# Reordering the first attention of a two-layer transformer kernel: context loaded between the token halves, first cosines earlier on TensorE, roots on ScalarE, sums on GpSimd ahead of weight scaling

### What is the reference?

```python
def _L0_xattn_ref(visual_features, text_features, Wv, bv, Wt, bt):
    v = jnp.einsum('bsd,hd->bsh', visual_features, Wv) + bv
    t = jnp.einsum('bsd,hd->bsh', text_features, Wt) + bt
    dots = jnp.einsum('bih,bjh->bij', v, t)
    vn = jnp.linalg.norm(v, axis=-1)
    tn = jnp.linalg.norm(t, axis=-1)
    denom = jnp.maximum(vn[:, :, None] * tn[:, None, :], EPS)
    return dots / denom
...
x = x + _L0_xattn_ref(_layernorm(x, axis=-1), ctx_768, L0_xattn_Wv, L0_xattn_bv, L0_xattn_Wt, L0_xattn_bt)
x = x + _L0_ffn_ref(_layernorm(x, axis=-1), L0_ffn_w_gate, L0_ffn_w_up, L0_ffn_w_down)
x = x + _L1_xattn_ref(_layernorm(x, axis=-1), ctx_768, L1_xattn_Wq, L1_xattn_Wk, L1_xattn_Wv, L1_xattn_Wout, L1_xattn_bout)
x = x + _L1_ffn_ref(_layernorm(x, axis=-1), L1_ffn_gate_w, L1_ffn_gate_b, L1_ffn_w1, L1_ffn_b1, L1_ffn_w2, L1_ffn_b2)
return x
```

### Which lines change?

The load of `ctxT` is issued between those of `x0` and `x1`, where it was behind both. The dummy matmuls ahead of the first real ones go from 18 to 14. The reciprocal deviations of the first norm come from a square root on ScalarE and a reciprocal on VectorE, where GpSimd computed a power; each half is normalised right after its own statistics. TensorE computes the text norms' rows and the first half's dot products ahead of the second half's transposes. VectorE takes the second half's normalisation in among the first half's steps, and does maxima and scales of the weights after it; all integers of the weights, and the third group's maxima, come after the first cosines. ScalarE turns the integers back to floats after all cosine products. GpSimd does both sums with the cosines ahead of the three weight scalings.

```diff
@@ -181,7 +181,7 @@
...
-        WARM = {"first loads": 18, "second layer norm": (4, 4), "token integers": 7, "up scale": 24,
+        WARM = {"first loads": 14, "second layer norm": (4, 4), "token integers": 7, "up scale": 24,
                 "quantisation": {2: 13, 3: 22, 4: 6}, "attention layer norm": 9,
...
@@ -215,8 +215,8 @@
...
             load(xs[:, 0:HB, :], x[:, 0:HB, :], ld["x0"])
+            load(ctxT[:, :], ctxT_in, ld["ctxT"])
             load(xs[:, HB:NB, :], x[:, HB:NB, :], ld["x1"])
-            load(ctxT[:, :], ctxT_in, ld["ctxT"])
             load(wf[:, :, :], wf_in, ld["wf"])
...
@@ -244,9 +244,8 @@
...
-                b = slice(k * HB, (k + 1) * HB) if k < 2 else slice(0, 1)
-                pool.wait_ge(var_ready, k + 1 if k < 2 else k + 3)
-                g.tensor_tensor(out=rstd[:, b], in0=mv[:, b, 1], in1=minus_half[:, b], op=ALU.pow).then_inc(rstd_ready, 1)
+                pool.wait_ge(var_ready, k + 5)
+                g.tensor_tensor(out=rstd[:, 0:1], in0=mv[:, 0, 1:2], in1=minus_half[:, 0:1], op=ALU.pow).then_inc(rstd_ready, 1)
...
@@ -256,8 +255,6 @@
...
             g.memset(ctx_lo[:, :, C:CW].bitcast(fp32), 0.0).then_inc(late_const, 1)
-            rstd_pow(0)
-            rstd_pow(1)
...
@@ -267,10 +264,9 @@
...
             add_cosines(0)
-            back_to_scale(0)
             add_cosines(1)
-            back_to_scale(1)
-            back_to_scale(2)
+            for w in range(3):
+                back_to_scale(w)
...
@@ -281,7 +277,7 @@
...
-            rstd_pow(2)
+            rstd_pow(0)
             pool.wait_ge(ld["small1"], 16)
...
@@ -291,7 +287,7 @@
...
                                 op=ALU.subtract).then_inc(q_lo_ready, 1)
-            rstd_pow(3)
+            rstd_pow(1)
             pool.wait_ge(dtop_ready, 1)
...
@@ -359,14 +355,14 @@
...
             visual(0)
-            turn_tokens(1)
+            text_rows(0)
             pe.wait_ge(vsq_ready, 1)
             squared_norms(vsq, range(0, 2), 1)
-            text_rows(0)
-            visual(1)
             pe.wait_ge(t_ready, 1)
...
             dot_products(0)
+            turn_tokens(1)
+            visual(1)
             pe.wait_ge(vsq_ready, 2)
...
@@ -609,6 +605,11 @@
...
+            def deviations(g, n):
+                act.wait_ge(var_ready, n)
+                af(std[:, g * HB:(g + 1) * HB], mv[:, g * HB:(g + 1) * HB, 1], ACT.Sqrt).then_inc(std_ready, 1)
+            deviations(0, 1)
+
             act.wait_ge(ld["small0"], 16)
...
@@ -642,10 +643,6 @@
...
-            def deviations(g):
-                act.wait_ge(var_ready, 3 + g)
-                af(std[:, g * HB:(g + 1) * HB], mv[:, g * HB:(g + 1) * HB, 1], ACT.Sqrt).then_inc(std_ready, 1)
-
             def take_values(f):
...
@@ -654,25 +651,25 @@
...
             norms(0)
+            deviations(1, 2)
             square_visual(0)
-            take_tokens(1)
             norms(1)
             norm_products(0, 2)
+            take_tokens(1)
+            norm_products(2, HB)
             square_visual(1)
-            norm_products(2, HB)
-            weights_back(0)
             norms(2)
-            weights_back(1)
             norm_products(HB, NB)
-            weights_back(2)
+            for w in range(3):
+                weights_back(w)
             act.wait_ge(ld["ctxT"], 16)
             af(ctxT_hi[0:C, :], ctxT[:, :], ACT.Copy).then_inc(ctxT_hi_ready, 1)
-            deviations(0)
+            deviations(0, 3)
             for f in range(2):
...
                    ).then_inc(AB_ready, 1)
-            deviations(1)
+            deviations(1, 4)
             take_values(0)
...
@@ -837,16 +834,22 @@
...
-            for h in range(2):
+            def first_stats(h):
                 dve.wait_ge(ld[f"x{h}"], 16)
...
                 norm_stats(h * HB, (h + 1) * HB)
-            for b in range(NB):
-                if b % HB == 0:
-                    dve.wait_ge(rstd_ready, b // HB + 1)
+
+            def reciprocal_deviations(h, n):
+                dve.wait_ge(std_ready, n)
+                link(v.reciprocal(rstd[:, h * HB:(h + 1) * HB], std[:, h * HB:(h + 1) * HB]))
+
+            first_stats(0)
+            reciprocal_deviations(0, 1)
+            for b in range(HB):
                 normalise(b).then_inc(xn_ready, 1)
+            first_stats(1)
...
@@ -873,19 +876,19 @@
...
+            reciprocal_norms(0)
+            reciprocal_deviations(1, 2)
+            normalise(HB).then_inc(xn_ready, 1)
+            normalise(HB + 1).then_inc(xn_ready, 1)
+            take_visual(0)
+            normalise(HB + 2).then_inc(xn_ready, 1)
+            reciprocal_norms(1)
+            normalise(HB + 3).then_inc(xn_ready, 1)
             dve.wait_ge(ld["wf"], 16)
-            for w in range(2):
-                link(weight_maxima(w))
-                weight_scales(w)
-            reciprocal_norms(0)
-            take_visual(0)
-            n = mark(weight_maxima(2))
-            reciprocal_norms(1)
-            dve.wait_ge(dve_done, n)
-            weight_scales(2)
-            weight_integers(0)
-            take_visual(1)
-            weight_integers(1)
+            link(weight_maxima(0))
+            weight_scales(0)
+            link(weight_maxima(1))
+            weight_scales(1)
...
@@ -902,7 +905,12 @@
...
             cosines(0)
+            link(weight_maxima(2))
+            weight_scales(2)
+            take_visual(1)
+            weight_integers(0)
             reciprocal_norms(2)
+            weight_integers(1)
             weight_integers(2)
...
@@ -929,14 +937,10 @@
...
-            def reciprocal_deviations(h):
-                dve.wait_ge(std_ready, h + 1)
-                link(v.reciprocal(rstd[:, h * HB:(h + 1) * HB], std[:, h * HB:(h + 1) * HB]))
-
-            reciprocal_deviations(0)
+            reciprocal_deviations(0, 3)
             for b in range(2):
                 normalise(b)
-            reciprocal_deviations(1)
+            reciprocal_deviations(1, 4)
             v.scalar_tensor_tensor(out=nmr[:, NB - 2:NB], in0=mv[:, NB - 2:NB, 0], scalar=-1.0, in1=rstd[:, NB - 2:NB],
...
@@ -1064,7 +1068,7 @@
...
             norm_stats(0, 1)
-            dve.wait_ge(rstd_ready, 3)
+            dve.wait_ge(rstd_ready, 1)
             normalise(0).then_inc(xn_ready, 1)
...
@@ -1118,7 +1122,7 @@
...
             norm_stats(0, 1)
-            dve.wait_ge(rstd_ready, 4)
+            dve.wait_ge(rstd_ready, 2)
             normalise(0).then_inc(xn_ready, 1)
...
```

### Where does the old version spend its time?

One profiled execution on the slowest core, in us unless ns is written; L12 is line 12 of the kernel. 1 busy time (PEld: TensorE's weight loads), 2 busy tenths in 40 slices (PEclk: granted clock), 3 DMA queues, 4 the chain that ended last, 5 costly groups with the idle time before them and its releaser, 6 DMA issues.

```text
span 114.2 us, 1903 instructions; the slowest of 8 cores (111.7 to 114.2 us)
## 1 busy us (share of the span) xinstructions
PE 103.8 (91%) x692; PEld 88.6 (78%) x692; DVE 82.1 (72%) x231; ACT 66.6 (58%) x135; POOL 18.9 (17%) x34
## 2 busy tenths in 40 slices
PE   5947999979799999998889999999999988999991
PEld 5934678869588999897867667777778577999990
DVE  5869377898999999899716939976766764383432
ACT  5004379765986999995015259786462820765740
POOL 7042005920196000000034400000000001100000
PEclk9999599999999999999999999999999999999999
DMA  3999999999400000000000000000000000000000
GB/s 66 199 303 341 275 318 344 333 353 329 165 0 6 3 0 0 0 0 6 0 0 3 0 0 0 0 6 0 0 0 0 0 0 0 6 0 0 0 0 23
DMA packets 1704, 8.78 MB, mean 77 GB/s; under 512 B 192, under 2 KB 576, under 8 KB 1312
## 3 DMA queue, kind: packets, MB, share of 16 engines
q1 hardware_dynamic: 1552, 8.61, 24.4%
q10 hardware_dynamic: 144, 0.07, 0.2%
HBM read 8.61 MB, written 0.07 MB: 76 GB/s over the span
## 4 chain that ended last, share of the span: by engine, by line
PE 54%; DVE 21%; ACT 7%; DMA 6%; issue 5%; POOL 4%; SPq 1%; DVEq 0%; ACTq 0%
PE ps L582 7%; PE ps L590 6%; DMA ctxT<-ctxT_dram 6%; DVE max_cols L1072 4%; PE ps L305 4%; PE ps L521 3%; PE ps L522 3%; PE ps L523 3%; DVE act L1000 3%; PE ps L512 3%; PE ps L513 3%; PE ps L514 3%; POOL xs L268 2%; PE ps L436 2%; PE ps L533 2%
## 5 line engine op out<-in xcount | busy, mean ns | idle before, releaser
L305 PE MATMUL ps<-ones 128*128 128x128 f32 x244 | 30.5, 283 | 1.3 <-POOL minus_half L240 1.3
L305 PEld LDWEIGHTS ps<-ones 128*128 128x128 f32 x244 | 29.6, 200 | 1.4 <-POOL minus_half L240 1.3
L782 ACT ACTIVATE E<-ps 128x512 f32<-128x512 f32 x16 | 9.7, 605 | 7.3 <-PE ps L514 6.7
L1081 DVE TENSOR_TENSOR P_lo<-E,P_hi 128x512 fp32r<-128x512 f32 x16 | 10.9, 688 | 4.1 <-ACT P_hi L784 3.9
L249 POOL TENSOR_TENSOR rstd<-mv,minus_half 128x4 f32<-128x4 f32 (+1 forms) x4 | 3.2, 794 | 55.9 <-DVE mv L819 55.9
L796 ACT ACTIVATE hid<-ps,small 128x128 f32<-128x128 f32 x32 | 9.1, 370 | 4.4 <-PE ps L582 4.4
L1072 DVE TENSOR_REDUCE max_cols<-ps 128x1 fp32r<-128x1024 f32 x8 | 9.4, 1216 | 2.8 <-PE ps L478 2.8
L582 PE MATMUL ps<-x4T,w 128*128 128x128 f32 x64 | 8.6, 278 | 0.4 <-ACT x4T L792 0.4
L590 PE MATMUL ps<-w,hid 128*128 128x128 f32 x64 | 8.3, 275 | 0.0
L582 PEld LDWEIGHTS ps<-x4T,w 128*128 128x128 f32 x64 | 7.8, 192 | 0.6 <-ACT x4T L792 0.6
L976 DVE TENSOR_REDUCE amax<-ps 128x1 f32<-128x512 f32 x12 | 8.1, 687 | 0.0
(11 more groups left out here) (192 smaller groups left out, 209.2 us busy)
## 6 DMA issues: line engine op xcount, KB each, us to landing
w<-w_dram SPq DMA_DIRECT2D x2, 2048.0 KB, 22.5
watt<-watt_dram SPq DMA_DIRECT2D x1, 1792.0 KB, 13.1
wf<-wf_dram SPq DMA_DIRECT2D x1, 576.0 KB, 7.9
xs<-x_dram SPq DMA_DIRECT2D x2, 256.0 KB, 4.7
b<-b_dram SPq DMA_DIRECT2D x1, 512.0 KB, 25.6
ctxT<-ctxT_dram SPq DMA_DIRECT2D x1, 384.0 KB, 7.1
ctx<-ctx_dram SPq DMA_DIRECT2D x1, 384.0 KB, 14.2
small<-small_dram SPq DMA_DIRECT2D x1, 88.0 KB, 13.9
```

Of the source, the lines that this page charges most:

```text
L305: mm(ps[:, bank, 0:P], ones[:, :], ones[:, :], start=True, stop=True)
L782: i = af(E[:, t, :], o, ACT.Exp, scale=SM_SCALE)
L1081: v.tensor_tensor(P_lo[:, t, :], E[:, t, :], P_hi[:, t, :].bitcast(fp32), ALU.subtract).then_inc(lo_dve, 1)
```

### How long did it take before?

| what | us |
|---|---|
| median of 3 runs | 115.49 (114.48 to 115.52) |
| the profiled execution: span of the slowest core, core 1 | 114.2 |
| spans of the other seven cores in the same execution | 111.7 to 112.8 |
| mean granted clock, core 1 / the other seven | 0.985 / 0.999 to 1.000 |
| `x0` read by VectorE, core 5 | 4.38 |
| dummy matmuls, core 5: first / last | 1.28 / 7.29 |
| TensorE pause ahead of the text matmuls, core 1 / core 5 | 1.91 / 1.56 |
| reciprocal of the second visual norms, start, core 5 | 16.98 |
| `wf` read by VectorE, core 1 | 10.26 |
| GpSimd power for four variances | 1.02 |
| the same step on ScalarE as in the second norm (root, then VectorE reciprocal) | 0.21 + 0.13 |
| GpSimd sum of one half / GpSimd scaling of one weight group | 1.58 and 1.27 / 0.83 |
| VectorE: maxima, scale and reciprocal of one weight group / integers of one | 0.93 / 0.55 |

### What did the forecast say?

No engine full; a chain from the loads to the second half's sum on GpSimd, then second statistics and the maximum over all tokens, sets the end. 115.49 - 1.4 + 0.8 = 114.9, plus a little for the clock: 115.0 us, range 113.9 to 116.3.

### Did it help?

Slower: a run takes 1.4% more time than it did.

The changed kernel took 116.38 us (median of 4 runs, 116.00 to 116.69) beside 115.0 for the kernel before; the ratio is 1.0143, with a 95% interval of 1.0101 to 1.0186. It is slower by 1.4%, and outside the predicted range. Some runs are slow, with a core at a granted clock of 0.985 or lower (one of 7, one of 6 and three of 10 in the first three experiments); the ratios leave them out, the medians do not.

What follows compares the result with a forecast made beforehand.

Steps and rivals of the forecast that it cites:

- The second half was to pay for the first: Second token half: VectorE starts its statistics 1.2 us later, so a core with a full clock loses about 0.8 us.
- the credit for the clock: Slowest core: a shorter TensorE pause mostly removes its clock loss, taking 1.4 us off 115.49 us.
- the loss of 0.8 on an undisturbed core: Full-clock core: second statistics move from 20.77 to about 21.55 us, so it loses about 0.8 us.
- The reason given for the credit: TensorE before the text matmuls: clock fell to 0.71 after a 1.91 us pause; the pause becomes about 1.1 us.
- the rest follows unchanged: Behind the second statistics and the maximum over all tokens: everything should shift with that point one for one.
- A step with about the right size for the wrong reason: VectorE, second visual norms' reciprocal: about 18.1 us where it was 16.98, after about 9.5 us of work and short waits.
- The aim missed: First cosines: near 15.2 us, 1.2 us earlier, through the earlier context, ScalarE's roots and TensorE's new order.
- strongest rival: Sparser TensorE work after 8 us lets one core's clock fall while the second half is late: 116.3 us; no separate chance.

Runs made afterwards that it cites:

- the first three experiments: Changed kernel with GpSimd's three weight scalings cut to one column each (115.66 us), with GpSimd's first sum held back (115.97 us), and with both edits (115.46 us).

### Why was the prediction wrong?

The main cause of the loss of 1.4% is that the new written order holds the second token half back and puts VectorE's work beside GpSimd's: from the text matmuls to the end the kernel takes 106.73 us where it took 103.98, and the earlier context gives only 1.39 us of the 2.75 back. With old loads, VectorE's old order and TensorE's and ScalarE's old order the time behind the text start was 104.38; with GpSimd's scalings cut short and its first sum held back, and everything else as changed, it was 105.51.

**What was right.** The second half was to pay for the first, so that a core at full clock loses. On core 5 the first cosines were put at 15.2 and came at 14.82, the second at 19.5 and came at 19.25, the second statistics at 21.55 and came at 21.32. The clock was 1.000 on all eight cores in all four runs. That the change protects the clock is not shown by this: of 23 runs of three kernels with the same loads and dummy matmuls (GpSimd's scalings cut short, its first sum held back, or both) five had a core at 0.985 or lower. It was three of 29 runs of the kernel before, and two of 19 of the changed kernels with the old loads.

**Failed step 1: the credit for the clock.** The prediction took 1.4 us off the median of 115.49, because the slowest core of one profiled execution had a granted clock of 0.71 in one stretch and ended 1.4 us behind the next. The median did not hold that loss. In every run whose cores are on record the time is 1.74 to 1.93 us above the span of the slowest core; by that an execution with a slowest core of 114.2 took about 116.0 us (an estimate), more than any of the four runs beside the changed kernel, 114.48 to 115.52. Later the same kernel took 114.61 (16 runs) and 114.79 us (13 runs) on two chips, and its three runs with a core at 0.985 took 115.83 to 116.06. So the sum began at 114.1, where the medians of the kernel before are 114.6 to 115.0. Against the four runs beside it (115.0) the credit was 0.9 us too large, and the loss of 0.8 on an undisturbed core 0.6 too small; against the later runs it is 0.5 to 0.7 and 0.8 to 1.0. Which of the two errors is the larger is open; the credit is what turned the forecast to the wrong side.

The reason given for the credit does not hold either. The prediction tied the fall of the clock to a TensorE pause of 1.91 us ahead of the text matmuls. The changed kernel had a pause of 1.91 us as well, on core 7, and the granted clock stayed at 1.00 there. In the kernel before, on core 1, the clock was still full up to 10.50 us, 1.65 us after that pause, and stood at 0.50 (1.2 GHz) from 11.50 on; behind the window and its length stand TensorE's busy time and, third from the end, the clock:

```profile
9.50:10.50 1.00, 1.00 (x6) 0.42 (x4) 1.00 (x5) 0.46 (x1) 0.00 (x0) 1.00 1.15 406
10.50:11.50 1.00, 0.64 (x4) 0.66 (x4) 0.93 (x4) 1.00 (x3) 0.00 (x0) 0.76 1.08 358
11.50:12.50 1.00, 1.00 (x7) 0.99 (x5) 0.59 (x3) 0.29 (x1) 0.00 (x0) 0.50 0.93 258
```

What made the clock fall there stays open. The fewer dummy matmuls did not end near 5.95 on every core either: in the changed kernel the last one started between 5.95 and 7.20 us, and on cores 1 and 3 the text matmuls followed the dummies without a pause, so that the dummies and not the context set their start.

**Failed step 2: the rest follows unchanged.** The prediction summed up to the second statistics and let everything behind them shift by the same amount. On core 5 these statistics came 0.55 us later than before, but the core ended 1.2 us later (114.0 instead of 112.8). GpSimd's three scalings, moved behind both sums, now run back to back into the second norm: the first normalisation took 1.03 us instead of 0.35, and the stage from the second sum to VectorE's product `nmr` 4.10 instead of 3.42. With the scalings cut to one column each that stage was 3.43 again. This 0.68 us was in no term of the sum.

The Trainium skill has this on the page "SBUF — State Buffer", section "Who interferes with whom": VectorE and GpSimd share a pair of ports as an exclusive lock, a tensor_scalar can use it in a 2-port mode, a VectorE instruction with two SBUF inputs meets a GpSimd instruction that reads SBUF, and whoever comes second waits until the other ends. The traces agree: tensor_scalars of 0.35 and 0.17 us took 1.03 and 0.88, and a tensor_tensor of about 0.55 took 1.39. The other direction shows in the kernel before on core 5, where VectorE's integers started at 17.06, GpSimd's sum at 17.14, and the sum took 1.58 us, the second one 1.27:

```profile
17.06 0.53 DVE L874 TENSOR_TENSOR wf_i<-wf,wf_rs 128x384 int16<-128x384 f32 x1
17.14 1.58 POOL L268 TENSOR_TENSOR xs<-xs,cosr 128x512 f32<-128x512 f32 x1 [7.36 <-DVE cosr L894]
```

**A step with about the right size for the wrong reason.** The prediction put the second visual norms' reciprocal on VectorE, which the second cosines need, at 18.1 us: the second half's statistics at 8.6, where `x1` arrives, and about 9.5 us of work behind them. On core 5 the reciprocal came at 17.81, but from a start at 7.64 and 10.17 us behind it, so two errors nearly cancelled, which is luck. The 0.67 us more behind the start are close to the 0.71 us for which GpSimd's first sum held VectorE's scale of the third weight group, a wait that was in no term either. Among the 9.5 us the prediction counted both normalisations; the first half's stands ahead of these statistics (6.36 us on core 5). And it is not `x1` that paces the chain. With the loads and the dummy matmuls put back to the old order, VectorE began these statistics at 7.23 us by the median instead of 8.03, ahead of the text matmuls and no longer behind them, and nothing changed behind the text start (106.74 us): on core 3 VectorE had the data and sat idle for 3.50 us ahead of the reciprocal of the text norms.

What lengthens the stage between the cosines by 2.39 us has two parts. One is the exclusion: 0.71 us on the third group's scale, which the stage lost when the first sum was held back (4.43 to 3.72). The rest, about 1.7 us, is written order, with two limits close to each other. TensorE and ScalarE turn and project the second half only after the first dot products, 5.59 instead of 3.66 us after the text start. With old loads and VectorE's old order the second cosines came 10.73 us after the text start at best and 11.16 by the median, where the changed kernel has 11.93; with TensorE's and ScalarE's old order too, 9.56, as before the change. So VectorE's order alone does not give the time back. TensorE's and ScalarE's old order alone was not run; in the changed kernel on core 5 the second visual norms were ready at 16.49 and their reciprocal began at 17.81, with VectorE busy all along, so it would be expected to give little.

**The aim missed.** The change was to bring the first cosines forward by TensorE's new order. The first dot products did start earlier: 4.95 us after the text start instead of 5.96 on core 5, where the text matmuls started at 7.32 and 8.86:

```profile
12.27 0.71 PE L349 MATMUL ps<-tT,vT 64*128 64x128 f32 x8
```

before the change:

```profile
14.82 0.71 PE L353 MATMUL ps<-tT,vT 64*128 64x128 f32 x8
```

But the first cosines came 7.50 us after it instead of 7.52. They also need the products of the norms on ScalarE, which ended at 14.72 on that core, 0.10 us ahead of the cosines, and VectorE's own work ahead of them. And the first sum, which follows, had over 3 us of slack before the second (GpSimd sat idle for 3.21 us between them on core 5), so an earlier first cosine was worth nothing by itself.

The prediction's strongest rival was that the clock falls on one core while the second half is late, 115.5 + 0.8 = 116.3 us. The measured 116.38 is close to it by luck: the clock fell on no core. From the later runs of the kernel before, 114.6 to 114.8, and the stages, 2.75 less 1.39, the sum is 116.0 to 116.2. The 0.2 to 0.4 us that are missing to 116.38 were not traced; the runs compared were taken at different times, and the time goes by the slowest core.

### What carries over to other kernels?

Ahead of a reordering, list for each VectorE instruction on the critical path which GpSimd instruction will run at that moment, and look at durations as well as idle times: an exclusion shows here as a 0.35 us instruction that takes 1.03, not as a wait. When one of two halves is moved forward on one engine, follow the other half through every engine, since the last half sets the end; here 1.0 us of earlier dot products bought 0.02 us of earlier cosines and cost the second half 1.9 us at its transposes. And do not subtract one profiled core's clock loss from a median of other runs; see first whether the median run had it.

### What did the runs show of the hardware?

- An instruction as small as 128x12 on VectorE was held for 0.71 us, most of the remainder of a GpSimd sum of 128x512. The three waits seen here were 0.71, 0.68 and about 0.84 us, for 12, 128 and 384 elements a partition on VectorE; GpSimd had 0.85, 0.94 and 0.97 us left by its records. So they do not go by the size of VectorE's instruction.
- The overlap need not cost anything at the very end of a GpSimd instruction: before, the normalisation at 22.17 started during a scaling recorded as 21.49 to 22.32 on core 5 and still took 0.35 us. After, with the next scaling right behind it, an overlap of the same 0.15 us cost 0.68.
- Issuing `ctxT` second made the text matmuls start 1.39 us earlier by the medians of the two profiles and delayed the transfer it overtook: VectorE read `x1` at 8.03 instead of 5.88. `x0`, still issued first, was read at 4.65 instead of 4.38 by these medians, but at 4.38 again in three more profiles with the new order, so a delay of `x0` is not shown. Single cores had a late `x0` in either order: 6.35 us on the slowest core of the changed kernel, whose text matmuls then started at 8.13, and 5.83 us on one core of a kernel with the old order.
- A TensorE pause of 1.91 us ahead of the text matmuls was followed by a granted clock of 0.71 between 8.85 and 14 us on one core of the kernel before, and of 1.00 on one core of the changed kernel.
